# A conv and a low-rank feed-forward in one kernel: the x front end of the first group starts two sections in, and its operands are made in the order of their use

## The chip, the cores and the metric

The kernel runs on one core of a Trainium2 chip. The core has a matrix engine (TensorE, PE in the profile), two engines for element-wise work (VectorE, DVE, and ScalarE, ACT), GpSimd (POOL) and an engine that here only starts transfers (SyncE, SP). They run side by side, each through its own list of instructions in a fixed order, and meet at semaphores: an instruction that waits holds up all that stands behind it on its engine. The metric is the device time of one execution in microseconds. Times of single instructions come from one execution that the hardware profiler recorded.

## What is computed

For 32 samples of 128 channels by 2048 positions, a grouped convolution of 9 taps with a context term, then a linear layer of 2048 by 2048 with a bias and a low-rank addition per sample, and the input added to all of it:

```python
out = lax.conv_general_dilated(x, weight, window_strides=(STRIDE,), padding=[(PAD, PAD)], dimension_numbers=('NCH', 'OIH', 'NCH'), feature_group_count=GROUPS)
ctx = jnp.einsum('nd,od->no', c, c_weight)
out = out + ctx[:, :, None] + bias[None, :, None]
...
y = jnp.einsum('bsd,od->bso', x, weight) + bias
A = lora_A[adapter_idx]
Bw = lora_B[adapter_idx]
lo = jnp.einsum('bsr,bor->bso', jnp.einsum('bsd,brd->bsr', x, A), Bw) * LORA_SCALE
return y + jnp.where(use_lora, lo, jnp.zeros((), dtype=y.dtype))
...
x = x + _L0_ffn_ref(_L0_cond_ref(x, cond_128, L0_cond_weight, L0_cond_c_weight, fside_S_0), L0_ffn_weight, L0_ffn_bias, L0_ffn_lora_A, L0_ffn_lora_B, L0_ffn_lora_start_indices)
```

## The kernel before

**The two phases.** Samples 0 and 1 are worked on in f32 while the weights come in, as 16 quads of 1 MB (`first_quad(j)` on TensorE, 16 matmul records each). Quads 0 to 7 give the first half of the output columns, quads 8 to 15 the second; `lora_first(0)` and `lora_first(1)` end the halves, and `evict_first(0)` and `evict_first(1)` on DVE take the results out of the four PSUM banks. As a quad goes by, DVE and ACT turn it into the blocks that the other 30 samples use: the linear layer runs there as a product of 2 x 2 blocks in seven multiplications, with each operand split into a high and a low f16 part. For quad j, `high_w1(j)` (ACT) and `low_w1(j)` (DVE) split three of the blocks, `sum_w(j)` (DVE, in place, after TensorE has used the quad) makes the sums, `high_w2(j)` (ACT) and `low_w2(j)` (DVE) split those. SP stores both to memory (`store_wo_a`, `store_wo_b`), from where the blocks are loaded again. The scale of a half has to be known first: `bound_w` and `w_max` for the first, `sum_w` on ACT (not DVE's function of that name) for the second, a reduction over partitions on POOL, then `w_scale(p)` on DVE.

**The groups.** The other samples come in seven groups of four (G = 0 to 6) and one of two. A group has 28 sections, t = 0 to 27; in each TensorE does one `product(G, p, i, pr)`: 24 big matmuls, operand i = 0 to 6 of sample pair pr = 0 or 1, in the order t = 14 p + 2 i + pr. An operand is made by `high_op(G, pr, i)` on ACT and then `low_op(G, pr, i)` on DVE; four of the seven need a sum first, `y_sum(G, pr, which)` on DVE. DVE takes each product out with `evict_slot`, one section behind, and `evict_extra` takes two more low-rank pieces. `stack_t` (DVE), `transpose_t` (TensorE) and `copy_t` (ACT) prepare the low-rank factor.

**The front end.** While group G is multiplied, the samples of group G + 1 are convolved, in eight units of half a sample, m = 0 to 7 (`unit_at`): `combine` (DVE, 3 instructions), `high_x` (ACT, 2) and `low_x` (DVE, 2), then two `conv`s of 12 matmuls behind the products of the next two sections, each with `copy_conv` (ACT, 2) and `conv_out` (DVE, 4). An even unit begins a sample and then waits for the scale (`x_max`, POOL, `x_scales`), its `combine` stands behind `conv_out`; an odd one stands ahead of it. `shift(G)` moves this grid in group 0, where samples 2 to 5 have no front end of this kind: they are convolved in f32 in the first phase (`conv_raw`, with `copy_raw` and `sum_raw` on ACT and `transpose_raw` on DVE), sample 2 at the end of the first half, samples 3 to 5 behind the quads in `RAW_AT`.

**What sets the order.** It is written out by hand for each engine. `OP_ORDER` says in which order a pair's operands are made, so that a product can wait for a count of `op_low`. ACT and DVE have each a list for the first phase and a function `section(G, t)` for the groups. A unit stands where this says:

```python
def shift(G):
    return 1 if G == 0 else 0
def unit_at(G, t, behind):
    at = t - behind - shift(G)
    return at // 3 if at >= 0 and at % 3 == 0 and at // 3 < x_units(G) else None
```

Within a section DVE runs, in this order, `evict_slot`, `evict_extra`, `x_max`, an odd unit's `combine`, `conv_out`, an even unit's `x_scales` and `combine`, `y_scales`, `stack_t`, `low_x`, and then the operands.

Of the kernel before, what the change touches and what calls it, by code (L numbers as in the profile page):

```python
# [14 lines left out]
P = 128  # L15
# [27 lines left out]
PROD = 7  # L43
# [8 lines left out]

OP_ORDER = [[0, 1, 3, 2, 4, 6, 5], [0, 1, 3, 4, 6, 2, 5], [0, 1, 3, 6, 4, 2, 5]]
# [5 lines left out]
RAW_AT = (8, 9, 11)  # L59
# [72 lines left out]
def shift(G):  # L132

    return 1 if G == 0 else 0
# [25 lines left out]
def build(nc, xq_d, xr_d, wq_d, g_d, pack_d, la_d, lb_d, starts_d, bscr_d, wsc_d, tb_d, at_d, out_d):  # L160
    from contextlib import ExitStack

    with ExitStack() as ctx:
# [38 lines left out]
        wbound = sb("wbound", [P, 12], F32)  # L202
# [174 lines left out]
        def op_no(G, pr, i):  # L377
            return PROD * G + OP_ORDER[2 if pr else min(G, 1)].index(i)

# [26 lines left out]
        def _(sp):  # L406
# [55 lines left out]
            for j in range(QUADS):  # L462
# [15 lines left out]
                if j == 9:  # L478
                    sp.wait_ge(conv_done, 16)
                    load_x(5)  # L480
# [245 lines left out]
        def _(act):  # L726
# [30 lines left out]
            def bound_w(j):  # L757
                act.wait_ge(s_quad[j], 16)
                if j > 4:
                    act.wait_ge(wbound_ready, j - 4)  # L760
                for h in range(2):
                    ins = nc.scalar.activation(scrap_w[:, h].bitcast(BF16), quad(j)[:, 1024 * h:1024 * (h + 1)],
                                               ACT.Abs, accum_out=wbound[:, 2 * j + h - 4:2 * j + h - 3])
                ins.then_inc(wbound_ready, 1)
# [86 lines left out]
            bound_w(4)  # L851
            copy_raw(1, 2)
            bound_w(5)
            copy_raw(1, 3)
            bound_w(6)
            bound_w(7)
# [26 lines left out]
            for j in range(8, QUADS):  # L883
                if j > 8 and j - 1 not in RAW_AT:
                    high_w1(j)
                    high_w2(j - 1)
                if j in RAW_AT:
# [10 lines left out]
                if j == 10:  # L898
                    high_op(0, 0, 0)
                    high_op(0, 0, 1)  # L900
                if j == 11:
                    high_op(0, 0, 3)
                if j == 12:
                    high_op(0, 0, 2)
# [850 lines left out]
```

## Time and profile before

| | us |
|---|---|
| median of 3 runs | 1529.01 |
| lowest and highest | 1527.74, 1531.07 |
| the profiled execution | 1524.68 |
| its span, first to last instruction | 1522.9 |

| engine | busy us | share of the span |
|---|---|---|
| TensorE (PE) | 1477.8 | 97% |
| VectorE (DVE) | 1111.3 | 73% |
| ScalarE (ACT) | 502.5 | 33% |
| GpSimd (POOL) | 150.7 | 10% |

A row of the timeline has the start, the duration, the engine, the line in the kernel, the operation, what is written and read, and how many instructions are merged in the row; in brackets stands the idle time of the engine ahead of it and what ended it. Rows of an engine overlap a little, as an instruction's end lies behind the next one's start.

### The profile page before, as it was taken

To read this page: it belongs to the slowest core of one execution; us is meant where nothing else is said; L and a number is where in the kernel's file an instruction comes from. 1 tells how busy PE (TensorE), PEld (TensorE's weight loads), DVE (VectorE), ACT (ScalarE), POOL (GpSimd) and SP (SyncE) were. 2 spreads that over 40 slices of the span, in tenths; PEclk is the share of its full clock that TensorE was granted. 3 is DMA by queue.
4 is the path that set the end of the run, shared out by engine and by line. 5 is a ranking of instruction groups with operands and counts; after the bars stand their busy time and mean duration, and the time that the engine had idled before them with its cause. 6 is when DMAs were issued, how large, how long until landed. Compare 5 with 4: busy or idle time off the path is not lost.

```text
span 1522.9 us, 20461 instructions
## 1 busy us (share of the span) xinstructions
PE 1477.8 (97%) x8011; PEld 767.1 (50%) x8011; DVE 1111.3 (73%) x1751; ACT 502.5 (33%) x637; POOL 150.7 (10%) x169
## 2 busy tenths in 40 slices
PE   6998969999999999999999999999999999999998
PEld 5455624544455555555455555555455554554443
DVE  6766798777877887778877887778887887752321
ACT  3764543232322333233232333233332333220000
POOL 2512010100101000010101001010101101010000
PEclk9999989999999999999999999999999999999999
DMA  9997586675767867687767868587766867669796
GB/s 380 341 371 272 191 308 259 242 277 201 283 238 247 305 225 269 227 290 257 261 243 245 307 237 283 222 285 260 256 249 237 309 227 269 248 233 369 257 389 249
DMA packets 85167, 411.89 MB, mean 270 GB/s; under 512 B 9617, under 2 KB 10129, under 8 KB 64593
## 3 DMA queue, kind: packets, MB, share of 16 engines
q1 hardware_dynamic: 76144, 383.97, 69.0%
q0 software_dynamic: 8352, 25.47, 5.4%
q8 instruction: 64, 1.05, 0.3%
q10 hardware_dynamic: 576, 1.16, 0.2%
q14 instruction: 31, 0.25, 0.0%
HBM read 344.69 MB, written 65.88 MB: 270 GB/s over the span
## 4 chain that ended last, share of the span: by engine, by line
PE 83%; DVE 2%; issue 1%; ACT 0%; DVEq 0%; ACTq 0%
PE out_ps L1610 24%; PE out_ps L1601 24%; PE out_ps L1603 23%; PE conv_ps L1523 9%; PE out_ps L1540 2%; PE mix_ps L1600 1%; PE mix_ps L1606 0%; DVE ops L1043 0%; DVE front L1209 0%; DVE tiles L1153 0%; DVE front L1220 0%; ACT front L838 0%; DVE cv L1231 0%; DVE pmax L1174 0%; ACT ops L810 0%
## 5 line engine op out<-in xcount | busy, mean ns | idle before, releaser
L1603 PE MATMUL out_ps<-ring,ops 128*128 128x512 f16 x1632 | 618.8, 379 | 0.0
L1601 PE MATMUL out_ps<-ring,ops 128*128 128x512 f16 x1632 | 618.7, 379 | 0.0
L1610 PE MATMUL out_ps<-ring,ops 128*128 128x512 f16 x1632 | 617.9, 379 | 0.0
L1153 DVE SCALAR_TENSOR_TENSOR tiles<-out_ps,oinv,tiles 128x512 f32<-128x512 f32 x210 | 157.1, 748 | 227.1 <-PE out_ps L1540 112.4
L1610 PEld LDWEIGHTS out_ps<-ring,ops 128*128 128x128 f16 x1632 | 159.2, 98 | 193.8 <-issue 1.3
L1601 PEld LDWEIGHTS out_ps<-ring,ops 128*128 128x128 f16 x1632 | 158.9, 97 | 180.0 <-issue 0.8
L827 ACT ACTIVATE cv<-conv_ps,es 128x512 f32<-128x512 f32 x104 | 71.5, 687 | 489.0 <-PE conv_ps L1523 489.0
L1603 PEld LDWEIGHTS out_ps<-ring,ops 128*128 128x128 f16 x1632 | 158.8, 97 | 128.6
L838 ACT ACTIVATE front<-front,scl 128x1024 f16<-128x1024 f32 x104 | 113.8, 1140 | 162.0 <-DVE front L1212 157.3
L1523 PE MATMUL conv_ps<-front,g_sp 128*128 128x256 f16 x1248 | 155.7, 275 | 8.6 <-DVE front L1220 5.6
L810 ACT ACTIVATE ops<-y,scl 128x1024 f16<-128x1024 f32 x104 | 115.2, 1139 | 114.8 <-PE out_ps L1540 51.3
L1071 DVE SCALAR_TENSOR_TENSOR ops<-y,scl,ops 128x1024 f16<-128x1024 f32 x104 | 130.2, 1275 | 24.9 <-ACT ops L810 24.8
L1523 PEld LDWEIGHTS conv_ps<-front,g_sp 128*128 128x128 f16 x1248 | 122.7, 99 | 44.2 <-DVE front L1220 6.5
L1220 DVE SCALAR_TENSOR_TENSOR front<-front,scl 128x1024 f16<-128x1024 f32 x104 | 128.6, 1277 | 0.0
L634 POOL DMA_INDIRECT bsel<-b_table_scratch,row_no x64 | 69.3, 1083 | 354.6 <-PE out_ps L1540 339.7
L1227 DVE TENSOR_TENSOR cv<-cv 128x256 f32<-128x256 f32 x104 | 43.7, 420 | 79.1 <-ACT cv L828 79.1
L1600 PE MATMUL mix_ps<-a_sel,ops 128*128 128x32 f16 (+1 forms) x480 | 87.0, 181 | 13.1 <-DVE front L1066 12.1
L628 POOL PARTITION_ALL_REDUCE amax<-pmax x32 | 18.7, 584 | 791.1 <-DVE pmax L1174 697.6
L1535 PE MATMUL out_ps<-ring,ops 128*128 128x512 f32 x192 | 86.1, 610 | 3.3 <-DVE ops L1003 3.3
L1606 PE MATMUL mix_ps<-a_sel,ops 128*128 128x16 f16 (+1 forms) x480 | 83.3, 173 | 0.0
L828 ACT ACTIVATE cv<-conv_ps,ctxb,es 128x512 f32<-128x512 f32 x104 | 80.2, 771 | 0.0
L1233 DVE STREAM_TRANSPOSE y<-cv 128x512 f32<-128x512 f32 x104 | 74.0, 711 | 3.5
(170 smaller groups left out, 1304.7 us busy)
## 6 DMA issues: line engine op xcount, KB each, us to landing
ring<-w_blocks_scratch SPq DMA_DIRECT2D x105, 2048.0 KB, 8.5
tiles<-in_xr SPq DMA_DIRECT2D x124, 256.0 KB, 6.7
out<-tiles SPq DMA_DIRECT2D x124, 256.0 KB, 6.1
xq<-in_xq SPq DMA_DIRECT2D x29, 1026.5 KB, 6.5
w_blocks_scratch<-ops SPq DMA_DIRECT2D x16, 1024.0 KB, 6.6
ring<-in_wq SPq DMA_DIRECT2D x12, 1024.0 KB, 14.4
w_blocks_scratch<-ops SPq DMA_DIRECT2D x16, 768.0 KB, 5.6
front<-w_blocks_scratch SPq DMA_DIRECT2D x3, 2048.0 KB, 12.8
```

The costliest lines, as they stand in the source:

```text
L810: nc.scalar.activation(operand(G, pr, i, 0), source(G, pr, i), ACT.Identity, scale=scl[:, ycol(j):ycol(j) + 1]).then_inc(op_high[pr], 1)
L838: nc.scalar.activation(xsp[:, 0, g], comb[:, g], ACT.Identity, scale=scl[:, X0 + n:X0 + n + 1]).then_inc(xh_ready, 1)
L1071: nc.vector.scalar_tensor_tensor(operand(G, pr, i, 1), source(G, pr, i), scl[:, ycol(j):ycol(j) + 1], operand(G, pr, i, 0), ALU.mult, ALU. ...
L1153: nc.vector.scalar_tensor_tensor(tile, out_ps[:, bank(G, p, i, pr), :], oinv[:, pair_no(G, pr), p:p + 1], tile, ALU.mult, ALU.add).then_in ...
L1220: nc.vector.scalar_tensor_tensor(xsp[:, 1, g], comb[:, g], scl[:, X0 + n:X0 + n + 1], xsp[:, 0, g], ALU.mult, ALU.subtract).then_inc(xl_re ...
L1523: ins = nc.tensor.matmul(conv_ps[:, c // 2, (c % 2) * HALF_J:(c % 2 + 1) * HALF_J], g_sp[:, gp, c, g, :], xsp[:, xp, g % 2, c, :], start=( ...
L1535: ins = nc.tensor.matmul(out_ps[:, 2 * s + c, :], y_first[:, s, KH * h + k, :], quad(j)[:, at:at + CHUNK], start=(k == 0 and h == 0), stop ...
L1600: nc.tensor.matmul(t_ps(pr, i), yh, a_of(pr, i, k), start=(k == 0), stop=False)
L1601: nc.tensor.matmul(out_ps[:, bk, :], yh, w_ring[at][:, k, 0], start=(fresh and k == 0), stop=False, skip_group_check=True)
L1603: nc.tensor.matmul(out_ps[:, bk, :], yh, w_ring[at][:, k, 1], start=False, stop=False, skip_group_check=True)
L1606: ins = nc.tensor.matmul(t_ps(pr, i)[:, :, 0], yl, a_of(pr, i, k)[:, :, 0], start=False, stop=(k == KH - 1))
L1610: ins = nc.tensor.matmul(out_ps[:, bk, :], yl, w_ring[at][:, k, 0], start=False, stop=(k == KH - 1), skip_group_check=True)
```

## The change

In group 0 the whole grid of the front end starts a section later (`shift` 2 instead of 1). The samples 3 to 5 are convolved behind quads 10, 11 and 12 instead of 8, 9 and 11. Operands are made in the order in which the products want them: those of pair 0 that come last (4, 5 and 6) and the sums go from the end of the first phase into sections 1 to 3. The first eviction of the first half, and ACT's copy of sample 2, stand ahead of other work; a quarter of the first half's bound goes from ACT to DVE; two loads of samples by SP stand a little later in its list. TensorE and POOL get no new work.

The tables, and SP's list over the quads:

```diff
-OP_ORDER = [[0, 1, 3, 2, 4, 6, 5], [0, 1, 3, 4, 6, 2, 5], [0, 1, 3, 6, 4, 2, 5]]
+OP_ORDER = [[[0, 1, 3, 2, 4, 5, 6], [0, 1, 6, 2, 3, 4, 5]], [[0, 1, 3, 4, 6, 2, 5], [0, 1, 3, 6, 4, 2, 5]]]
...
-RAW_AT = (8, 9, 11)
+RAW_AT = (10, 11, 12)
...
-    return 1 if G == 0 else 0
+    return 2 if G == 0 else 0
...
                 if j == 9:
-                    sp.wait_ge(conv_done, 16)
-                    load_x(5)
...
+                if j == 11:
+                    sp.wait_ge(conv_done, 16)
+                    load_x(5)
                 if j == 12:
-                    sp.wait_ge(conv_done, 24)
-                    load_x(6)
                     blocks_written(0)
                     load_block(0)
                 if j == 13:
+                    sp.wait_ge(conv_done, 24)
+                    load_x(6)
```

ACT, in the first phase and in `section` of group 0 (in the first phase the same `high_op` calls stood behind the RAW_AT block, at j = 10 to 13):

```diff
-            bound_w(4)
+            bound_w(5, 0)
             copy_raw(1, 2)
-            bound_w(5)
+            bound_w(5, 1)
             copy_raw(1, 3)
...
+            copy_raw(2, 0)
             sum_w(15)
-            for g in range(2):
-                copy_raw(2, g)
-                sum_raw(2, g)
+            copy_raw(2, 1)
+            sum_raw(2, 0)
+            sum_raw(2, 1)
             high_w2(7)
...
+                if j == 11:
+                    high_op(0, 0, 0)
+                    high_op(0, 0, 1)
+                    high_op(0, 0, 3)
+                if j == 12:
+                    high_op(0, 0, 2)
+                if j == 13:
+                    high_op(0, 1, 0)
                 if j in RAW_AT:
...
-            high_op(0, 0, 4)
-            high_op(0, 0, 6)
             high_op(0, 1, 1)
             high_w2(15)
-            high_op(0, 0, 5)
...
                     if t == 1:
+                        high_op(0, 1, 6)
+                        high_op(0, 1, 2)
                         high_op(0, 1, 3)
-                        high_op(0, 1, 6)
                     if t == 2:
+                        high_op(0, 0, 4)
                         high_op(0, 1, 4)
-                        high_op(0, 1, 2)
+                        high_op(0, 0, 5)
+                    if t == 3:
+                        high_op(0, 0, 6)
```

DVE, in the first phase (again the operands stood behind the RAW_AT block before); its `section` changes as ACT's does, with `y_sum(0, 1, 2)` ahead of `low_op(0, 1, 2)` and `y_sum(0, 1, 4)` ahead of `low_op(0, 1, 4)`:

```diff
-            low_w2(7)
+            for s in range(2):
+                for c in range(2):
+                    evict_first(0, s, c)
             dve.wait_ge(wsum_ready, 16)
             nc.vector.tensor_reduce(pmax[:, WX + 1:WX + 2], wsum[:], AX.X, ALU.max).then_inc(pmax_ready, 1)
+            low_w2(7)
...
+                if j == 11:
+                    y_scale(0)
+                    low_op(0, 0, 0)
+                    low_op(0, 0, 1)
+                    y_sum(0, 0, 3)
+                    y_sum(0, 0, 1)
+                    low_op(0, 0, 3)
+                if j == 12:
+                    y_sum(0, 0, 2)
+                    low_op(0, 0, 2)
+                    y_sum(0, 0, 4)
+                if j == 13:
+                    y_scale(1)
+                    low_op(0, 1, 0)
+                    y_sum(0, 1, 3)
+                    y_sum(0, 1, 1)
...
+                    if j == RAW_AT[0]:
+                        y_bound(0)
+                    if j == RAW_AT[2]:
+                        y_bound(1)
                 if j == 14:
+                    low_w1(15)
                     x_max(RAW)
+                    low_w2(14)
...
-            low_op(0, 0, 4)
-            low_op(0, 0, 6)
             low_op(0, 1, 1)
             x_scales(RAW)
+            low_w2(15)
             combine(1, 0)
-            low_w2(15)
-            low_op(0, 0, 5)
```

DVE at the end of the first half, before. `y<-cv` is `transpose_raw`, `ops<-front` `low_w2(7)`, `a_sel` the low part of the low-rank factor, `tiles<-out_ps` `evict_first(0)`:

```order
L1003 STREAM_TRANSPOSE y<-cv 128x16x32 [waits ye_ready]
L1043 SCALAR_TENSOR_TENSOR ops<-front,scl,ops 128x4x512 [waits wh2_ready]
L1323 TENSOR_REDUCE pmax<-wsum 128x1 [waits wsum_ready]
L1326 SCALAR_TENSOR_TENSOR a_sel<-y,scl,a_sel 128x24x16 [waits ah_ready]
L1326 SCALAR_TENSOR_TENSOR a_sel<-y,scl,a_sel 128x24x16 x2
L1066 TENSOR_TENSOR tiles<-out_ps,tiles 128x512 [waits s_tin00,out_done]
L1066 TENSOR_TENSOR tiles<-out_ps,tiles 128x512 [waits s_tin01,out_done]
```

And the same place in the changed kernel:

```order
L1006 STREAM_TRANSPOSE y<-cv 128x16x32 [waits ye_ready]
L1069 TENSOR_TENSOR tiles<-out_ps,tiles 128x512 [waits s_tin00,out_done]
L1069 TENSOR_TENSOR tiles<-out_ps,tiles 128x512 [waits s_tin01,out_done]
L1069 TENSOR_TENSOR tiles<-out_ps,tiles 128x512 [waits s_tin02,out_done]
L1069 TENSOR_TENSOR tiles<-out_ps,tiles 128x512 [waits s_tin03,out_done]
L1331 TENSOR_REDUCE pmax<-wsum 128x1 [waits wsum_ready]
L1046 SCALAR_TENSOR_TENSOR ops<-front,scl,ops 128x4x512 [waits wh2_ready]
L1335 SCALAR_TENSOR_TENSOR a_sel<-y,scl,a_sel 128x24x16 [waits ah_ready]
```

The four evictions moved ahead of `low_w2(7)` and the a_sel step.

DVE at the start of group 0, before, from the first `evict_slot` (`tiles<-out_ps,oinv`) to the first `low_x` (`front<-front`). `ops<-y` with `op_high0` or `op_high1` is a `low_op` of pair 0 or 1, `y<-y` a `y_sum`:

```order
L1153 SCALAR_TENSOR_TENSOR tiles<-out_ps,oinv,tiles 128x512 [waits s_tin00,out_done]
L1071 SCALAR_TENSOR_TENSOR ops<-y,scl,ops 128x1024 [waits op_high1] x2
L1089 TENSOR_TENSOR y<-y 128x1024 [waits op_sum1,op_low1]
L1093 TENSOR_TENSOR y<-y 128x1024 [waits op_sum1,op_low1]
L1153 SCALAR_TENSOR_TENSOR tiles<-out_ps,oinv,tiles 128x512 [waits s_tin10,out_done]
L1220 SCALAR_TENSOR_TENSOR front<-front,scl 128x1024 [waits xh_ready,dve_chain]
```

In the changed kernel, the last twelve rows up to the first `low_x`; ahead of them stand the first two `evict_slot`, one `y_sum` and four `low_op`:

```order
L1096 TENSOR_TENSOR y<-y 128x1024 [waits op_sum1,op_low1]
L1074 SCALAR_TENSOR_TENSOR ops<-y,scl,ops 128x1024 [waits op_high1]
L1074 SCALAR_TENSOR_TENSOR ops<-y,scl,ops 128x1024 [waits op_high0]
L1156 SCALAR_TENSOR_TENSOR tiles<-out_ps,oinv,tiles 128x512 [waits evac,out_done]
L1102 TENSOR_REDUCE t_f<-mix_ps 128x16 [waits tt_done,ts_ready,t_done]
L1110 CAST t_stack<-scl 128x3
L1113 TENSOR_SCALAR t_f<-t_f,inv 128x16 [waits t_seen]
L1117 CAST t_stack<-t_f 128x48 [waits dve_chain]
L1120 TENSOR_TENSOR t_f<-t_f,t_stack 128x16 [waits dve_chain]
L1122 CAST t_stack<-t_f 128x32 [waits dve_chain]
L1125 TENSOR_TENSOR t_stack<-t_f,t_stack 128x16 [waits dve_chain]
L1223 SCALAR_TENSOR_TENSOR front<-front,scl 128x1024 [waits xh_ready,dve_chain]
```

A third `evict_slot` and a `stack_t` came ahead of the first `low_x`, and operands moved between its two sides.

DVE at unit 4 (`front<-xq` is `combine(1, 4)`), before; `tiles` by L1168 is `evict_extra`:

```order
L1209 TENSOR_TENSOR front<-xq 128x2x512 [waits xl_ready,s_xodd]
L1211 TENSOR_TENSOR front<-xq 128x2x256
L1212 TENSOR_TENSOR front<-xq 128x2x256
L1071 SCALAR_TENSOR_TENSOR ops<-y,scl,ops 128x1024 [waits op_high0]
L1153 SCALAR_TENSOR_TENSOR tiles<-out_ps,oinv,tiles 128x512 [waits s_tin12,out_done]
L1168 SCALAR_TENSOR_TENSOR tiles<-out_ps,oinv,tiles 128x512 [waits evac,lora_done]
L1220 SCALAR_TENSOR_TENSOR front<-front,scl 128x1024 [waits xh_ready,dve_chain]
```

And in the changed kernel:

```order
L1212 TENSOR_TENSOR front<-xq 128x2x512 [waits xl_ready,s_xodd]
L1214 TENSOR_TENSOR front<-xq 128x2x256
L1215 TENSOR_TENSOR front<-xq 128x2x256
L1156 SCALAR_TENSOR_TENSOR tiles<-out_ps,oinv,tiles 128x512 [waits s_tin00,out_done]
L1223 SCALAR_TENSOR_TENSOR front<-front,scl 128x1024 [waits xh_ready,dve_chain]
```

The `low_op` between `combine` and `low_x` is gone from there: it stands a section ahead of the unit now.

## Rows read from the trace of the kernel before

**Rows 1.** Windows by stage: us, then each engine's busy us (instructions), TensorE clock, DMA

```profile
121.66:222.01 100.35, 88.91 (x276) 52.49 (x276) 76.15 (x90) 51.48 (x62) 12.19 (x10) 0.94 0.75 265
222.01:243.81 21.80, 19.37 (x120) 8.89 (x120) 21.24 (x28) 9.50 (x8) 1.87 (x2) 0.87 0.88 332
...
400.00:600.00 200.00, 200.00 (x1180) 102.70 (x1179) 162.73 (x254) 68.04 (x83) 18.52 (x19) 1.00 0.74 260
...
1200.00:1400.00 200.00, 200.00 (x1133) 100.81 (x1131) 138.42 (x219) 55.74 (x70) 12.43 (x13) 1.00 0.74 265
```

**Rows 2.** Timeline of TensorE, around its idle times from 100 us on

```profile
111.46 5.42 PE L1509 MATMUL conv_ps<-y,tiles 128*128 128x256 f32 x24 [1.60 <-ACT cv L737]
121.79 8.83 PE L1535 MATMUL out_ps<-ops 128*128 128x512 f32 x16 [4.90 <-DVE tiles L1066]
...
140.84 7.03 PE L1535 MATMUL out_ps<-ops 128*128 128x512 f32 x16
...
209.67 1.03 PE L1548 MATMUL out_ps<-bsel,tt 128*128 128x512 bf16 x4
222.75 0.24 PE L1600 MATMUL mix_ps<-a_sel,ops 128*128 128x64 f16 x1 [12.05 <-DVE front L1066]
...
236.38 0.18 PE L1600 MATMUL mix_ps<-a_sel,ops 128*128 128x32 f16 x1
...
245.19 2.72 PE L1523 MATMUL conv_ps<-front,g_sp 128*128 128x256 f16 x12 [3.07 <-issue]
...
327.24 2.74 PE L1523 MATMUL conv_ps<-front,g_sp 128*128 128x256 f16 x12 [2.97 <-DVE front L1220]
...
368.35 1.48 PE L1523 MATMUL conv_ps<-front,g_sp 128*128 128x256 f16 x12 [2.59 <-DVE front L1220]
```

**Rows 3.** Timeline of ACT at the end of the first half

```profile
108.41 1.06 ACT L754 ACTIVATE cv<-ring 128x1024 bf16<-128x1024 f32 x1 [1.87 <-DMA ring<-in_wq]
...
110.65 0.67 ACT L737 ACTIVATE cv<-conv_ps,ctxb 128x512 f32<-128x512 f32 x1
```

**Rows 4.** Timeline of DVE there: `evict_first(0)` and the first step of `w_scale(1)`

```profile
119.26 2.47 DVE L1066 TENSOR_TENSOR tiles<-out_ps,tiles 128x512 f32<-128x512 f32 x4
121.66 0.14 DVE L984 TENSOR_SCALAR amax<-amax 128x1 f32<-128x1 f32 x1
```

**Rows 5.** Timeline of DVE: `evict_first(1)` and the first `low_x`

```profile
222.01 2.48 DVE L1066 TENSOR_TENSOR front<-out_ps,front 128x512 f32<-128x512 f32 x4
...
243.81 2.47 DVE L1220 SCALAR_TENSOR_TENSOR front<-front,scl 128x1024 f16<-128x1024 f32 x2
```

**Rows 6.** Waits of DVE from 121.6 to 222.1: us in total, times, longest

```profile
DVE ops L1032 <- PE out_ps L1535: 7.7, 2, 4.9
DVE ring L1032 <- PE out_ps L1535: 4.9, 1, 4.9
...
DVE ops L1071 <- ACT ops L810: 3.7, 3, 1.3
```

**Rows 7.** Timeline of POOL: the reductions over partitions behind `y_bound(0)` and `y_bound(1)`

```profile
143.12 0.36 POOL L628 PARTITION_ALL_REDUCE amax<-pmax  x1 [0.53 <-DVE pmax L1050]
185.82 1.25 POOL L628 PARTITION_ALL_REDUCE amax<-pmax  x1 [42.34 <-DVE pmax L1050]
```

**Rows 8.** Groups by line, 222 to 260 us: busy us, mean ns, idle before

```profile
L1071 DVE SCALAR_TENSOR_TENSOR ops<-y,scl,ops 128x1024 f16<-128x1024 f32 x8 | 9.9, 1278 | 0.2 <-ACT ops L810 0.2
...
L1153 DVE SCALAR_TENSOR_TENSOR tiles<-out_ps,oinv,tiles 128x512 f32<-128x512 f32 x4 | 3.0, 746 | 0.9 <-PE out_ps L1610 0.9
```

**Rows 9.** Window over one `stack_t` and its neighbour's end: us, DVE's busy us (instructions)

```profile
251.49:252.81 1.32, 1.18 (x8) 1.00 0.00 0
```

**Rows 10.** Timeline of DVE at unit 4: the `low_op` behind `combine`

```profile
323.39 1.28 DVE L1071 SCALAR_TENSOR_TENSOR ops<-y,scl,ops 128x1024 f16<-128x1024 f32 x1 [3.30 <-ACT ops L810]
```

**Rows 11.** Timeline of ACT at unit 4: `high_x`, then the `high_op`

```profile
320.13 2.19 ACT L838 ACTIVATE front<-front,scl 128x1024 f16<-128x1024 f32 x2 [2.49 <-DVE front L1212]
322.22 1.13 ACT L810 ACTIVATE ops<-y,scl 128x1024 f16<-128x1024 f32 x1
```

More of the change, by code:

```diff
@@ L201, in build @@
         inv = sb("inv", [P, COLS], F32)
[L202 removed]
+        wbound = sb("wbound", [P, 11], F32)
         wsum = sb("wsum", [P, 16], F32)
@@ L755, in sum_w, with bound_w @@
                                          accum_out=wsum[:, 2 * (j - 8) + h:2 * (j - 8) + h + 1]).then_inc(wsum_ready, 1)
[L757 to L764, printed above, removed]
+            def bound_w(j, h):
+                if h == 0:
+                    act.wait_ge(s_quad[j], 16)
+                    if j > 5:
+                        act.wait_ge(wbound_ready, j - 5)
+                ins = nc.scalar.activation(scrap_w[:, h].bitcast(BF16), quad(j)[:, 1024 * h:1024 * (h + 1)], ACT.Abs,
+                                           accum_out=wbound[:, 2 * j + h - 5:2 * j + h - 4])
+                if h == 1:
+                    ins.then_inc(wbound_ready, 1)
             def high_w1(j):
@@ L850, in _ @@
             copy_raw(1, 1)
-            bound_w(4)
+            bound_w(5, 0)
             copy_raw(1, 2)
-            bound_w(5)
+            bound_w(5, 1)
             copy_raw(1, 3)
-            bound_w(6)
-            bound_w(7)
+            for j in (6, 7):
+                for h in range(2):
+                    bound_w(j, h)
             for j in range(8):
@@ L1302, in _ @@
             w_max(3)
-            for g in range(GROUPS):
-                transpose_raw(1, g)
-            dve.wait_ge(wbound_ready, 4)
+            transpose_raw(1, 0)
+            transpose_raw(1, 1)
+            w_max(4)
+            transpose_raw(1, 2)
+            transpose_raw(1, 3)
+            dve.wait_ge(wbound_ready, 3)
             settle()
@@ L1328, in _ @@
             ins.then_inc(al_ready, 1)
-            for s in range(2):
-                for c in range(2):
-                    evict_first(0, s, c)
             w_scale(1)
@@ L1340, in _ @@
             for j in range(8, QUADS):
-                if j > 8 and j - 1 not in RAW_AT:
+                if 8 < j < 15 and j - 1 not in RAW_AT:
                     low_w1(j)
                     low_w2(j - 1)
+                if j == 11:
[14 more added lines that the diff above has]
+                    y_sum(0, 1, 1)
                 if j == 15:
@@ L1354, in _ @@
                     transpose_raw(n, 3)
-                if j == RAW_AT[0]:
-                    y_bound(0)
-                if j == 10:
-                    y_scale(0)
-                    low_op(0, 0, 0)
-                    low_op(0, 0, 1)
-                if j == 11:
-                    y_bound(1)
-                    y_sum(0, 0, 3)
-                    y_sum(0, 0, 1)
-                    low_op(0, 0, 3)
-                if j == 12:
-                    y_sum(0, 0, 2)
-                    low_op(0, 0, 2)
-                    y_sum(0, 0, 4)
-                    y_scale(1)
-                if j == 13:
-                    low_op(0, 1, 0)
-                    y_sum(0, 1, 3)
-                    y_sum(0, 1, 1)
+                    if j == RAW_AT[0]:
+                        y_bound(0)
+                    if j == RAW_AT[2]:
+                        y_bound(1)
                 if j == 14:
+                    low_w1(15)
                     x_max(RAW)
+                    low_w2(14)
             for s in range(2):
@@ L1421, in section @@
                     if t == 1:
-                        low_op(0, 1, 3)
                         low_op(0, 1, 6)
                         y_sum(0, 1, 2)
+                        low_op(0, 1, 2)
+                        low_op(0, 1, 3)
+                    if t == 2:
+                        low_op(0, 0, 4)
                         y_sum(0, 1, 4)
-                    if t == 2:
                         low_op(0, 1, 4)
-                        low_op(0, 1, 2)
+                        low_op(0, 0, 5)
+                    if t == 3:
+                        low_op(0, 0, 6)
                     if t == 5:
```

11 lines of the change are left out of this document (1 added, 10 removed).

## The prediction

> **What bounds the kernel now.** I read the busy time of each engine by stage first, then TensorE's timeline around its idle times, then VectorE (DVE) and ScalarE (ACT) around the same moments. From 400 us on TensorE is busy without a gap: the stretch shown has 200.00 of 200.00 us, and the four that follow it up to 1400 us read the same [rows 1]. No edit touches the groups after the first, so whatever the change does has to come out of the first 370 us, and there out of TensorE's idle times. The reader is to see six of them after 100 us: 1.60 and 4.90 us around the end of the first half of the weights, 12.05 us ahead of the first product of group 0, 3.07, 2.97 and 2.59 us ahead of three convs [rows 2]. (One more, of under a microsecond, I leave out.) After some of them the clock had fallen too: after 4.90 us a quad (16 matmul records) took 8.83 us where one without idle ahead of it took 7.03; after 3.07 and 2.97 us a conv took 2.72 and 2.74 us, after 2.59 us it took 1.48 [rows 2]. The first three are work at the granted 1.2 GHz, the others at 2.4.
>
> **Part 1: the end of the first half.** ACT's `copy_raw(2, 0)` stood behind `sum_w(15)`, which waited until 108.41 for a load and held it until 110.65 [rows 3]; TensorE waited 1.60 us for that copy. Now the copy stands ahead, at about 106.5, right behind the conv's first 12 matmuls. The wait of 1.60 goes. DVE's `evict_first(0)` stood behind `low_w2(7)` and the a_sel step, and began at 119.26 [rows 4]. Now it stands behind the two transposes alone: the second copy can still start only at 110.65, its transpose ends at 112.1, the four evictions take 2.4 us, to 114.5. TensorE's conv ends at 111.46 + 5.42 - 1.60, that is 115.2, so the 4.90 us go as well, and with them the slow clock (8.83 - 7.03 = 1.8 us). The bound's move to DVE (`w_max(4)`) and SP's two later loads I book at nothing: `w_max(4)` lies where DVE waited for ACT's copies of sample 1, beside ACT's other bounds, and uncovered it would hold the first quad by its own length, some 2 us; the load of sample 5 still stands a whole quad and a sample's convs ahead of its use. TensorE alone would then end the first phase 1.6 + 4.9 + 1.8 = 8.3 us sooner, at 210.7 - 8.3 = 202.4 (its last row before the long idle starts at 209.67 and takes 1.03) [rows 2].
>
> **Part 2: the second half of the weights.** The 12.05 us end when DVE reaches `evict_first(1)` at 222.01 [rows 5], so DVE decides. From `w_scale(1)` at 121.66 to there are 100.35 us: 76.15 busy [rows 1], about 1.0 of steps between dependent small operations, so 77.2 of work and 23.1 of waits for other engines. The change leaves the same instructions in this stretch, only in another order, so the 77.2 stay. It shifts both ends:
> The start. From 114.5: `low_w2(7)` waits for ACT, whose `high_w2(7)` now comes behind two copies and two sums that start at 110.65, so it begins at 114.9 and takes 2.3; the a_sel step 1.6; `w_scale(1)` begins at 118.75, not 121.66.
> The waits. 7.7 + 4.9 = 12.6 us of the 23.1 are `sum_w` waiting for TensorE to finish a quad, because the three samples' convs stand between quads [rows 6]. Now quads 8 to 10 follow each other and TensorE is ahead of DVE from 122 on; these 12.6 go. Most waits for the copies and high parts of ACT go too, since DVE comes later than ACT there; I keep 1.1 for `low_w1(8)`, 1.3 in four small ones for `low_w2`, 1.1 for `low_w2(12)`. The operand steps keep their hop (DVE sum, ACT high part, DVE low part): three waits, 3.7 us [rows 6], and a fourth, for `low_op(0, 1, 0)`, is new, as `y_scale(1)` now stands right ahead of it: 5.0. New is also that `y_scale` follows `y_bound` at once, so that DVE waits for POOL's all-reduce, twice; before, that lay under other work. Bounds: with DVE idle the all-reduce took 0.36 us, beside DVE's two-input sums 1.25 [rows 7]. As DVE itself is the one that waits, I take the short one with its two hand-overs, 0.75 each, 1.5 in all; the long one would add 1.8. The Trainium skill (page SBUF — State Buffer, section "SBUF: two separate sides") calls the port pair that VectorE shares with GpSimd an exclusive lock; by it the all-reduce meets no lock here, and the two rows agree. Sum of the waits: 1.1 + 1.3 + 1.1 + 5.0 + 1.5 = 10.0.
> So `evict_first(1)` starts at 118.75 + 77.2 + 10.0 = 206.0 instead of 222.01: **16.0 us sooner**. It can't be sooner than TensorE's 202.4; if each of the eleven kept waits were half as long again it would be 211. Convs 3 to 5 wait for ACT's copies, which wait for DVE's transposes: some 0.4 us for TensorE, hidden, as TensorE then still waits about 3.6 us for DVE. The long idle of 12.05 shrinks to about 4; the clock will still fall, as it did after 4.90, so I book no gain for that.
>
> **Part 3: the head of group 0.** With E for the start of `evict_first(1)`, DVE now reaches the first `low_x` at E + 21.8 (243.81) [rows 5]. In the new order it has seven `low_op` ahead of it, not six (+1.2), three `evict_slot`, not two (+0.7) [rows 8], and one `stack_t`, seven small instructions, 1.3 us [rows 9]. It waits more for ACT: 1.3 where `low_op(0, 1, 2)` directly follows its `y_sum`, 1.2 where `low_op(0, 0, 4)` has ACT's two `high_x` in front, 0.3 for `low_w2(15)`, less the 0.3 there is now: +2.5. So E + 27.5, and the conv 1.4 later, E + 28.9. TensorE has four products to do first instead of three: two took 222.75 to 236.38, a third to 242.1 [rows 2], hence E + 0.7 + 13.6 + 2 x 5.6 = E + 25.5. Idle 3.4 instead of 3.1, slow clock as before: **+0.3**. What hides the extra DVE work is the fourth product.
> Two margins become thin. `high_x(1, 1)` now shares its section (t = 5) with `copy_t`, which waits for TensorE's transpose in that section: from the same durations low_x ends about 0.6 us behind the product. `stack_t(0, 1, 0)` now stands ahead of `low_x(1, 2)` at t = 9: about 0.3. **+0.9** together; idle times that short are booked without a loss of clock, as after the 2.59 us [rows 2]. ACT's `high_op(0, 1, 4)` waits for the store of `wo_b(15)`, issued at about E + 10 and wanted at E + 20.6; ACT's queue would be held behind it, but a 1 MB store lands well inside that.
>
> **Part 4: the two later stalls.** At t = 13 and t = 19 DVE's `low_op` (323.39, after 3.30 us of waiting) [rows 10] waits for ACT's `high_op`, which ACT starts at 322.22, behind the two `high_x` from 320.13 [rows 11]. Behind that `low_op` are queued two evictions and the `low_x` that the conv waits for. With the front end a section later, units 4 and 6 fall on t = 14 and t = 20, where no `low_op` stands. Then the chain from the end of the conv ahead is 1.4 (ACT's copy) + 2.2 (`conv_out`) + 0.7 + 2.4 (`combine`) + 0.7 (an eviction) + 1.3 + 0.1 = 8.8, at t = 20 with `y_scales` 10, against two products, 10.6 or more. The stalls go: 2.97 + 1.3 of slow clock (2.74 against 1.48), and 2.59: **-6.9**.
>
> **Sum.** -16.0 + 0.3 + 0.9 - 6.9 = -21.7 us. The profiled execution took 1524.68 us (span 1522.9), so 1503.0; the median of the runs, 1529.01, lies 4.3 above it, and the same difference gives **1507.3 us**.
>
> **Rivals.**
> (a) The two later stalls stay. Their chain may be too long by itself, not by the `low_op`. Against it: between 400 and 1400 us the same chain runs with no `low_op` in its section, and TensorE has no gap [rows 1]. For it: at t = 20 only 0.6 us are spare. Then -21.7 + 6.9 = -14.8, 1514.
> (b) The hops cost more, E is 211, because ACT's queue is tightly interleaved with copies, sums and high parts: -16.7, 1512.
> (c) DVE's waits all but vanish and TensorE's 202.4 decides: -25, 1504.
> (d) The work is only moved: DVE is over 95% busy from 222 to 244 (21.24 of 21.80, [rows 1]), and what the second half gains is waited for again within group 0. It needs 20 us of new idle there; the sums above show 5. No change, 1528 to 1530.
> (e) Slower. The front end of group 1 is finished a section later: `y_sum(1, 1, 3)` and its low part go to t = 26, beside `conv_out`, some 7.9 us of DVE in a section of 5.3, after 8.9 at t = 25 with `x_max`. By my sums DVE enters group 1 about 3 us behind and the first `low_x` there is 0.5 us early. If the lag passes that point and isn't worked off, every one of group 1's eight units stalls as units 4 and 6 do now, 8 x 4.3 = 34 us: +13, 1542. Against it: from 400 us DVE has a fifth of its time free (162.73 of 200.00) [rows 1], so a lag of 3 us is gone in three or four sections.
>
> **Chances.** Forecast 0.62, (a) 0.14, (b) 0.10, (c) 0.07, (d) 0.03, (e) 0.04. A measurement of this kernel tells about 0.2%, 3 us, from no change. Faster 0.93, same 0.03, slower 0.04. The forecast's own range is 1503 to 1511; with (c) inside and (a) and (b) reached, 1501 to 1515; (d) and (e) are left out.
>
> **What would show it.** Around 115 us the second-half quads start without idle, the first quad at 7.0 us; `evict_first(1)` starts near 206 and TensorE's idle ahead of it is about 4; the first group-1 conv still waits about 3.4; no conv between 300 and 370 waits over 1 us; the gain is complete there and the rest of the trace only shifted. Wrong would be an E above 211, a wait of 2 us or more at units 4 or 6, or any idle in group 1.

## The result, and the profile after

The changed kernel took 1505.66 us, median of four runs (1504.64 to 1506.37), beside 1528.89 for the kernel before: a ratio of 0.9846 (95% interval 0.9829 to 0.9863), 23.2 us less. The forecast was 1507.3, 21.7 less. The profiled execution took 1505.44 us, its span 1503.6.

Four marks of the traces carry the reading: **L**, the start of ACT's `sum_w(15)`, when the load of quad 15 has landed; **W**, the first step of `w_scale(1)`; **E**, the start of `evict_first(1)`; and the end of the span. ACT's timeline of the changed kernel has L at 110.86, not 108.41 as in [rows 3], and further down the high part of quad 11, which waits for a store:

```profile
106.58 0.69 ACT L737 ACTIVATE cv<-conv_ps,ctxb 128x512 f32<-128x512 f32 x1
110.86 1.06 ACT L754 ACTIVATE cv<-ring 128x1024 bf16<-128x1024 f32 x1 [3.59 <-DMA ring<-in_wq]
113.10 0.67 ACT L737 ACTIVATE cv<-conv_ps,ctxb 128x512 f32<-128x512 f32 x1
...
145.32 1.58 ACT L773 ACTIVATE ops<-ring,scl 128x1536 f16<-128x1536 f32 x1 [0.98 <-DMA w_blocks_scratch<-ops]
```

DVE's timeline has `evict_first(0)`, W, the low part of quad 11, E and the first `low_x` (before: [rows 4, 5]):

```profile
114.44 2.45 DVE L1069 TENSOR_TENSOR tiles<-out_ps,tiles 128x512 f32<-128x512 f32 x4
120.98 0.15 DVE L987 TENSOR_SCALAR amax<-amax 128x1 f32<-128x1 f32 x1
146.93 1.82 DVE L1025 SCALAR_TENSOR_TENSOR ops<-ring,scl,ops 128x1536 f16<-128x1536 f32 x1 [2.30 <-ACT ops L773]
210.33 2.48 DVE L1069 TENSOR_TENSOR front<-out_ps,front 128x512 f32<-128x512 f32 x4
237.42 2.47 DVE L1223 SCALAR_TENSOR_TENSOR front<-front,scl 128x1024 f16<-128x1024 f32 x2
```

TensorE's timeline answers to [rows 2]. The wait of 1.60 us became one of 2.84, with slow clock behind it (5.49 us for 12 records of which 12 ahead of it took 2.76), since the second copy still stands behind the late load; the 4.90 us are gone, quads 8 and 9 run through without idle (14.30 us; the granted clock is 0.94 up to 126 us and 1.00 behind it). The 12.05 us ahead of the first product are 3.48, the third product starts at 223.96, and the first group-1 conv waits 3.52:

```profile
108.22 2.76 PE L1518 MATMUL conv_ps<-y,tiles 128*128 128x256 f32 x12
113.82 5.49 PE L1518 MATMUL conv_ps<-y,tiles 128*128 128x256 f32 x12 [2.84 <-ACT cv L737]
119.10 14.30 PE L1544 MATMUL out_ps<-ops 128*128 128x512 f32 x32
...
206.78 0.81 PE L1557 MATMUL out_ps<-bsel,tt 128*128 128x512 bf16 x3
211.07 0.20 PE L1609 MATMUL mix_ps<-a_sel,ops 128*128 128x64 f16 x1 [3.48 <-DVE front L1069]
...
223.96 0.18 PE L1609 MATMUL mix_ps<-a_sel,ops 128*128 128x32 f16 x1
...
238.80 2.21 PE L1532 MATMUL conv_ps<-front,g_sp 128*128 128x256 f16 x12 [3.52 <-issue]
```

All of TensorE's waits from 225 to 420 us (total, times, longest) are that one and a small one: the 2.97 and 2.59 us at units 4 and 6 are gone:

```profile
PE conv_ps L1532 <- issue: 3.5, 1, 3.5
PE conv_ps L1532 <- DVE front L1223: 0.2, 1, 0.2
```

DVE's waits from 118 to 216 us; no line names TensorE any more, as two did in [rows 6]:

```profile
DVE ops L1074 <- ACT ops L811: 5.0, 4, 1.3
DVE ops L1025 <- ACT ops L773: 3.7, 3, 2.3
DVE ops L1046 <- ACT ops L781: 2.9, 6, 1.0
DVE amax L987 <- POOL amax L628: 1.0, 2, 0.5
```

### The profile page after: what moved, and what is told of

It reads as the page before. It is cut to its first block, busy times and chain, and to the rows that moved or that the text cites. A ratio compares the mean times of both kernels' runs of the same rounds, so it can differ in the third digit from the quotient of the medians.

```text
span 1503.6 us, 20395 instructions
## 1 busy us (share of the span) xinstructions
PE 1472.1 (98%) x7949; PEld 766.4 (51%) x8011; DVE 1113.2 (74%) x1752; ACT 500.7 (33%) x633; POOL 151.2 (10%) x169
## 3 DMA queue, kind: packets, MB, share of 16 engines
q8 instruction: 64, 1.05, 0.3%
## 4 chain that ended last, share of the span: by engine, by line
PE 73%; issue 1%; DVE 1%; ACT 0%; DVEq 0%
PE out_ps L1619 21%; PE out_ps L1610 21%; PE out_ps L1612 21%; PE conv_ps L1532 8%; PE out_ps L1549 1%; PE mix_ps L1609 1%; PE mix_ps L1615 0%; DVE tiles L1156 0%; DVE ops L1074 0%; ACT ops L811 0%; PE mix_ps L1564 0%; DVE front L1223 0%; DVE y L1092 0%; DVE front L1214 0%; DVE front L1215 0%
```

## The experiments

The marks of every trace, taken from the same rows as above (us; medians of all runs of that kernel). The gain is the median of the kernel before in the runs beside it, less this one: that kernel took 1528.89 us beside the changed kernel's first runs and 1526.13 to 1528.34 beside the others, so kernels of different rows are compared by their gains, and steps of 1 or 2 us by their marks (the changed kernel itself has gains 1.1 apart):

| kernel | L | W - L | E - W | end - E | median | gain |
|---|---|---|---|---|---|---|
| before | 108.41 | 13.25 | 100.35 | 1300.9 | 1528.89 | |
| control_before | 110.17 | 13.23 | 100.10 | 1300.6 | 1526.93 | 0.9 |
| changed | 110.86 | 10.12 | 89.35 | 1293.3 | 1505.66 | 23.2 |
| control_after | 109.67 | 10.11 | 88.79 | 1293.4 | 1503.54 | 24.3 |
| half1_back | 110.01 | 13.15 | 92.64 | 1293.3 | 1510.27 | 17.6 |
| raw_back | 107.91 | 10.11 | 97.56 | 1293.3 | 1514.54 | 12.4 |
| shift_back | 108.44 | 10.11 | 88.94 | 1309.5 | 1519.63 | 8.2 |
| order_back | 109.60 | 10.11 | 88.50 | 1292.0 | 1502.79 | 23.3 |
| bound_back | 110.36 | 10.12 | 89.06 | 1294.4 | 1505.28 | 21.6 |
| half1_early | (W 116.41) | | 91.04 | 1293.3 | 1500.76 | 26.2 |
| head_late_ops | 111.41 | 10.11 | 88.86 | 1293.5 | 1505.70 | 21.2 |
| head_stack | 111.08 | 10.11 | 88.64 | 1287.8 | 1500.00 | 26.1 |
| both_stack | (W 115.57) | | 90.82 | 1288.7 | 1495.66 | 30.5 |
| max_late | (W 115.45) | | 88.78 | 1287.5 | 1493.47 | 34.9 |

Where W stands in place of L, ACT came to quad 15 after its load and no longer shows when it landed.

**The two kernels again.** No edit.

> The kernel before, unaltered. Its first trace came from an execution of 1524.68 us, 4.2 under the median of 1528.89. Theory: the executions differ in when the last loads of the first half of the weights land, and the first trace shows an early one (in it ACT waited 1.87 us for quad 15, until 108.41). Then a new trace shows ACT's sum_w(15) starting at 109 to 111 and a span of 1524 to 1529. Rival: the 4 us lie elsewhere, in the clock at the start or spread over the groups; then sum_w(15) starts at 108.4 again whatever the span is.

> The changed kernel, unaltered: 1505 to 1506 us. In its first trace sum_w(15) on ACT started at 110.86, after 3.59 us of waiting for the load of quad 15, 2.45 us later than in the trace of before, and w_scale(1) started at 120.98 instead of the forecast 118.75. Theory: chance of that execution. A new trace shows another landing, and w_scale(1) and evict_first(1) move with it, one for one. Rival: the edited order itself brings the load late; then sum_w(15) starts at 110.5 to 111 again and evict_first(1) at 210.

ACT's timeline in control_before:

```profile
110.17 1.06 ACT L754 ACTIVATE cv<-ring 128x1024 bf16<-128x1024 f32 x1 [3.92 <-DMA ring<-in_wq]
```

and in control_after:

```profile
109.67 1.06 ACT L754 ACTIVATE cv<-ring 128x1024 bf16<-128x1024 f32 x1 [3.32 <-DMA ring<-in_wq]
```

L moves from one execution to the next, 107.9 to 111.4 over the eleven traces that show it, later or earlier with either order; W follows it to within 0.1 us for each order. In control_after L is 1.19 us earlier than in the first trace, W 1.20 and E 1.76: the theory of chance, and not the rival's 110.5 to 111. The part of control_before's theory that L makes the executions of before differ by 4 us is not borne out: L was 1.76 us later and the span only 1.2 longer. The two traced executions of before took 1524.68 and 1525.93, where its runs go up to 1531.1; no trace shows one that long, so that part stays open.

**The end of the first half in the old order.**

```diff
-            copy_raw(2, 0)
             sum_w(15)
+            copy_raw(2, 0)
...
+            low_w2(7)
...
+            for s in range(2):
+                for c in range(2):
+                    evict_first(0, s, c)
             w_scale(1)
```

> The changed kernel with the end of the first half in the old order: ACT's copy_raw(2, 0) behind sum_w(15), DVE's evict_first(0) behind low_w2(7) and the a_sel step. All else as in the changed kernel. Theory (after the change DVE, not TensorE, sets the end of the first phase): TensorE's waits of 1.6 and 4.9 us and the slow clock come back, but only what DVE loses counts: w_scale(1) comes 0.7 to 2.9 us later and the median is 1506.5 to 1509. Rival: TensorE's path counts whole: +5 to +8, 1511 to 1514. Second rival: nothing, within 1 us of the changed kernel, since DVE is held by the load of quad 15 in both.

6.7 us slower than control_after, between the theory's 1506.5 to 1509 and the rival's 1511 to 1514: TensorE's path counts for more than the theory has it. W - L is back at 13.15 (3.0 us), and E - W is 3.9 longer. DVE's timeline shows TensorE's lateness reaching DVE after all, in `sum_w(8)`:

```profile
133.01 0.69 DVE L1035 TENSOR_TENSOR ops<-ops 128x512 f32<-128x512 f32 x1 [3.65 <-PE out_ps L1544]
```

**The convs behind quads 8, 9 and 11 again.**

```diff
-RAW_AT = (10, 11, 12)
+RAW_AT = (8, 9, 11)
```

(SP's two loads go back with it.)

> The changed kernel with samples 3 to 5 convolved behind quads 8, 9 and 11 again, and SP's loads of samples 5 and 6 back at j = 9 and 12; all else as in the changed kernel, whose two traces have 89.35 and 88.79 us from w_scale(1) to evict_first(1), that of before 100.35. Theory (the convs between the quads made DVE wait for TensorE, 12.6 us): those waits come back, DVE's waits for the all-reduce stay, the stretch takes 98 to 102 us again and the median is 1512 to 1517. Rival: the stretch got shorter because the operands come in another order and the first half ends sooner; then it takes 89 to 92 us and the median is 1503 to 1507.

E - W is 97.56, 8.8 more than in control_after and a little under the theory's 98; the median, 1514.54, is inside. (The traced execution took 1510.69.) DVE's waits from 116 to 216 us have TensorE in them again, but for 9.8 us, not 12.6:

```profile
DVE ring L1034 <- PE out_ps L1543: 4.9, 1, 4.9
DVE ops L1034 <- PE out_ps L1543: 4.9, 1, 4.9
```

**The front end one section in again.**

```diff
-    return 2 if G == 0 else 0
+    return 1 if G == 0 else 0
...
+                        low_op(0, 0, 6)
-                    if t == 3:
-                        low_op(0, 0, 6)
```

> The changed kernel with the front end of group 0 one section in again, not two; the operand (0, 0, 6) goes with it from section 3 to section 2 on ACT and DVE, since the first conv_out overwrites what it is made from. All else as in the changed kernel. Theory (the low_op between combine and low_x makes the two later stalls): TensorE waits again ahead of the convs of units 4 and 6, about 3.0 and 2.6 us, the first followed by slow clock, +6.9; the first group-1 conv waits 3.5 to 4.5 (+0.5 at most). 1512 to 1513. Rival: the stalls went because the start of group 0 is earlier or its operands come in another order; then no wait over 1 us at units 4 and 6, and 1505 to 1507.

The 5.6 us at units 4 and 6 came back as expected, but the whole is 16.1 us, not the 6.9 to 7.4 of the theory. TensorE's waits from 225 to 420 us:

```profile
PE conv_ps L1530 <- issue: 6.9, 1, 6.9
PE conv_ps L1530 <- DVE front L1222: 5.6, 2, 3.0
PE mix_ps L1562 <- DVE t_f L1101: 2.8, 1, 2.8
```

ACT's timeline shows what my reading had missed: the first `high_x` overwrites what `evict_first(1)` left in `front`, and waits for its store to land, until E + 15.9:

```profile
223.42 2.19 ACT L839 ACTIVATE front<-front,scl 128x1024 f16<-128x1024 f32 x2 [8.77 <-DMA out<-front]
```

Behind it on ACT stands the `high_op` of operand (0, 1, 6), and DVE's timeline has the wait for that:

```profile
226.68 1.28 DVE L1073 SCALAR_TENSOR_TENSOR ops<-y,scl,ops 128x1024 f16<-128x1024 f32 x1 [6.64 <-ACT ops L811]
```

In the changed kernel the same `high_x` stands a section later, behind three operands, starts at 227.51 (E + 17.2) and waits for nothing.

**The operands' old order, with the shift kept.**

```diff
+            low_op(0, 0, 4)
+            low_op(0, 0, 6)
             low_op(0, 1, 1)
...
+            low_op(0, 0, 5)
```

(and sections 1 and 2, and ACT's list, as they were.)

> The changed kernel with the operands' old order and places from evict_first(1) on: (0, 0, 4), (0, 0, 6), (0, 0, 5) ahead of section 0, then (0, 1, 3), (0, 1, 6) and both y_sums in section 1, (0, 1, 4), (0, 1, 2) in section 2. The front end stays two sections in, the convs behind quads 10 to 12. E is the start of evict_first(1); the changed kernel has its first low_x at E + 27.1 and its end at E + 1293.3 to 1293.4, the kernel before at E + 21.8 and E + 1300.6 to 1300.9. Theory (the shift needs the new order little: the same operands stand ahead of the first low_x, only their hops differ): low_x at E + 25.5 to 28.5, the end at E + 1292 to 1295, the median 1503 to 1507. Rival (the order matters as much as the shift: the first products wait for their operands where DVE makes three others first): a wait of 1 us or more at products 1 to 3 of group 0, the end at E + 1296 or more, 1507 to 1511.

The theory: the first `low_x` stands at E + 25.79, the end at E + 1292.0, 1.4 us sooner than in the changed kernel. With the old order the shift saves 8.7 us behind E (1300.7 to 1292.0); the new order on top of it costs 1.4 by the marks, so that 7.4 are left. The runs show no difference (gains 23.3, and 23.2 and 24.3 for the changed kernel). For the new order from E on, which the title names beside the shift, no gain is shown.

**The bound on ACT again.**

```diff
-            w_max(4)
...
-            dve.wait_ge(wbound_ready, 3)
+            dve.wait_ge(wbound_ready, 4)
```

> The changed kernel with the whole bound of the first half of the weights on ACT again (no w_max(4) on DVE); all else as in the changed kernel. The forecast booked this edit at nothing. In the changed kernel's traces the first quad starts at 37.26 and 37.34, in those of before at 37.57 and 37.72. Theory: the first quad starts 0.2 to 0.4 us later and the median stays within 1 us of the changed kernel's 1503.5, as the load of quad 15 comes later than either. Rival: the head of the kernel decides when the loads are issued, and 0.5 to 2 us of the gain over the forecast come from here; then 1505 or more.

1505.28, between the two medians of the changed kernel: no difference shown, though by the letter it misses the theory's 1 us around 1503.5 and meets the rival's 1505. The marks speak against the rival: the first quad starts at 37.28, no later than in the changed kernel (0.2 us more idle ahead of it, 3.32 for 3.12, and no more), L, W and E lie between those of the two traces of the changed kernel, and the 1.0 us more lies behind E, where the first group-1 conv waits longer (last section).

**Copies ahead of the load.**

```diff
             copy_raw(2, 0)
-            sum_w(15)
             copy_raw(2, 1)
+            high_w2(7)
+            sum_w(15)
```

(on DVE the a_sel step goes behind `w_scale(1)`.)

> The changed kernel, with ACT's copy_raw(2, 1) and high_w2(7) also ahead of sum_w(15), and on DVE low_w2(7) ahead of the reduction over the 16 sums, and the a_sel step behind w_scale(1) and one transpose. In the changed kernel's traces w_scale(1) starts 10.1 us behind the start of ACT's sum_w(15), which waits for the load of quad 15. Theory (two copies, a high part and all that hangs on them are queued behind one load that they don't need): with the load at 109.7, evict_first(0) starts at 110.5 instead of 113.2, w_scale(1) at 116.3 instead of 119.8; the a_sel step of 1.7 then lies behind it and covers a wait of 1.1: evict_first(1) comes 2.5 to 3.5 us sooner and TensorE's wait of 1.6 to 2.8 us ahead of sample 2's last conv goes. 1500 to 1501. Rival: something else sets the end of this stretch, such as the store that ACT's high_w2(7) waits for; then under 1 us.

1500.76, a gain of 26.2: 1.9 and 3.0 us more than the changed kernel's two, near the theory. W comes as forecast, E only in part: it is at 207.45, 1.1 us sooner than in control_after (208.57) and not 2.5 to 3.5, as the a_sel step now lies behind W and the waits from there to E are no shorter. (The traced execution took 1502.56.) DVE's timeline has `evict_first(0)` at 111.14 and W at 116.41, and ACT's `sum_w(15)` no longer waits for the load:

```profile
111.14 2.44 DVE L1069 TENSOR_TENSOR tiles<-out_ps,tiles 128x512 f32<-128x512 f32 x4
...
116.41 0.15 DVE L987 TENSOR_SCALAR amax<-amax 128x1 f32<-128x1 f32 x1 [0.50 <-POOL amax L628]
```

**Operands behind the first low_x, in two steps.** First the operands alone:

```diff
                     if t == 2:
                         low_op(0, 0, 4)
-                        y_sum(0, 1, 4)
-                        low_op(0, 1, 4)
-                        low_op(0, 0, 5)
                     if t == 3:
+                        y_sum(0, 1, 4)
+                        low_op(0, 0, 5)
                         low_op(0, 0, 6)
+                        low_op(0, 1, 4)
```

(ACT's list likewise, and (0, 1, 5) from section 5 to 7.)

> The changed kernel, with two operands of group 0 later: (0, 0, 5) and (0, 1, 4), its y_sum too, go from section 2 to section 3, behind the first low_x, and (0, 1, 5) from section 5 to 7, on ACT and DVE. Theory (3.7 us of operands that no product wants yet stand ahead of the first low_x, which the first group-1 conv waits for): low_x starts at E + 23.4 instead of E + 27.1, TensorE's idle of 3.5 us ahead of that conv shrinks to under 0.5 and the slow clock behind it goes. 1498 to 1501. Rival: DVE is only late elsewhere; waits of the same size turn up at the next units, and the median stays within 1 us of 1503.5.

Half of the theory held: `low_x` at E + 23.57, and the conv starts after 0.2 us of idle. The time did not get shorter (end at E + 1293.5). TensorE's timeline has the wait a section later, at a transpose:

```profile
244.20 0.22 PE L1564 MATMUL mix_ps<-eye,t_stack 128*128 128x128 bf16 x1 [3.92 <-DVE t_f L1102]
```

It waits until `stack_t` of the other pair has read its piece of `mix_ps`. In the second step `stack_t` stands ahead of `conv_out`:

```diff
+                if (G, t) == (0, 4):
+                    stack_t(0, 0, 1)
                 for behind, odd in ((2, 0), (3, 1)):
                     k = unit_at(G, t, behind)
```

> As head_late_ops, in which the wait of 3.5 us ahead of the first group-1 conv went and one of 3.9 came at TensorE's transpose of pair 0, which waits for the first instruction of DVE's stack_t of pair 1; that one stood behind evict_slot and conv_out in section 4, held up by the moved operands. Here stack_t(0, 0, 1) stands ahead of conv_out in section 4, and (0, 1, 4) with its y_sum goes to the end of section 4. All else as in head_late_ops. Theory (that one place took the gain): DVE reaches stack_t at E + 29.0 instead of E + 33.5, TensorE needs it at about E + 29.9, so both waits are under 0.5 us and the slow clock behind them goes; the end at E + 1288 to 1290 and 4 to 5.5 us off the changed kernel, 1499 to 1501. Rival: DVE has too much work in the first six sections, the wait moves on to unit 1 or to the products; end at E + 1292 or more and 1502 to 1506.

The end at E + 1287.8, 5.6 us sooner than in the changed kernel, and 1500.00: the theory in what it gains. One wait is left where both were to be under 0.5; TensorE from 225 to 420 us:

```profile
PE conv_ps L1536 <- issue: 1.6, 1, 1.6
```

**Both, and one step more.** both_stack is the sum of half1_early and head_stack; max_late moves one more step of DVE (and others to make room for it, as its text says):

```diff
                     low_w1(15)
-                    x_max(RAW)
                     low_w2(14)
...
             sum_w(15)
+            x_max(RAW)
             low_op(0, 1, 1)
```

> half1_early (1500.76 us) and head_stack together. Theory: the one ends with evict_first(1), the other begins there, so the gains add: half1_early less 4 to 5.5, 1495 to 1497. Rival: they share the same slack of DVE and the sum is 1 to 2 us only, 1498 to 1500.

> both_stack (1495.66 us), with x_max of the first group-1 sample on DVE, 2.3 us, behind evict_first(1) and sum_w(15), not ahead; to make room for it ahead of the first low_x, operand (0, 0, 4), 1.3 us and a wait of 1.0, goes from section 2 to 3 on ACT and DVE, and stack_t(0, 0, 1) from section 4 to 3, ahead of operand (0, 0, 6). In both_stack TensorE has no wait from the first product to 1400 us, and 3.5 us ahead of that product, where it waits for DVE's evict_first(1). Theory (that wait is DVE's work alone, and x_max is the one step there that nothing wants so early): E comes 2.3 us sooner, the wait ahead of the first product falls to about 1.2, none comes in its place, 1493 to 1494. Rival: the all-reduce behind x_max, or DVE's later sections, take it back as a wait at the first group-1 conv or at the transposes: 1495 to 1497.

1495.66, a gain of 30.5 where half1_early has 26.2 and head_stack 26.1: the two add, and the rival's 1498 to 1500 is out. TensorE's only wait from 200 to 1400 us in both_stack:

```profile
PE mix_ps L1613 <- DVE front L1070: 3.5, 1, 3.5
```

and in max_late:

```profile
PE mix_ps L1610 <- DVE front L1069: 1.7, 1, 1.7
PE conv_ps L1533 <- issue: 1.3, 1, 1.3
```

1493.47, a ratio of 0.9775 (0.9760 to 0.9790) to before. E came 2.2 us sooner as the theory has it; of the rival there is a wait of 1.3 us at the conv.

## Why the forecast held, step by step

The change between the marks, from the two traces of each kernel: -3.1 from L to W, -11.2 from W to E, -7.4 behind E, together -21.7. The forecast had -2.9, -13.1 and -5.7. That the sum is so close is luck in part: two steps missed in opposite directions, by 1.9 and 1.7 us. The runs show 23.2 and 24.3, which is 1.5 and 2.6 more than the marks explain; that stays open. Between the two first traces the gain is only 19.2 (1524.68 to 1505.44), as L came 2.45 us later in the second; the 4.3 us that the forecast put between trace and median did not hold for the changed kernel, whose trace lies 0.2 under its median.

- **Part 1.** W - L was to be 10.34 (118.75 - 108.41) and is 10.1. What failed is that I took "the second copy can still start only at 110.65" as a time and not as a distance from a load: with L at 110.86, TensorE's conv ended at 119.1, not 115.2, after a longer wait than the one removed. With L at 109.67 the quads started at 115.74, and with L at 108.44 (shift_back) there was no such wait and they started at 114.74. half1_early shows that nothing but the order ties that copy to the load. While the load is under way the DMA engines are full: windows of 5 us of the changed kernel from 95 to 110 us have a DMA share of 1.02 to 1.05 and 409 to 420 GB/s. The Trainium skill (page DMA: Bandwidth & Descriptors, section "Where 436 GB/s comes from") puts the ceiling of the 16 ports at 435.2 GB/s; the rows stay just under it.
- **The bound and SP's loads at nothing.** For the bound nothing else was shown (bound_back). The loads were not tried alone.
- **Part 2.** The work was right: 76.07 us busy from W to E, and 76.15 before. The hops were right (5.0). Of the 12.6 us of waits that were to go, all did, but 2.8 were put down to the wrong edit. They are the wait in `sum_w(8)`, ahead of which no conv of samples 3 to 5 stands; DVE's timeline before has:

```profile
130.66 0.69 DVE L1032 TENSOR_TENSOR ops<-ops 128x512 f32<-128x512 f32 x1 [2.81 <-PE out_ps L1535]
```

  This one hung on the late end of the first half: half1_back brings it back (3.65), raw_back only the other two (4.9 each). The waits were 12.4, not 10.0: the step that failed is "1.1 for `low_w1(8)`" as the only wait of that kind. The wait of `low_w1(11)`, 2.30, came on top: ACT's high part of quad 11 now stands behind a conv's copy and then waits for a store (0.98 here, 2.82 in control_after), issued by SP at 133.20 beside the results of the first half. The operands' new places between the quads were undone in no run. The all-reduces were cheaper than booked, two DVE waits of 0.48 for POOL's 0.36 and 0.35:

```profile
154.03 0.36 POOL L628 PARTITION_ALL_REDUCE amax<-pmax  x1 [11.85 <-DVE pmax L1053]
188.24 0.35 POOL L628 PARTITION_ALL_REDUCE amax<-pmax  x1 [33.86 <-DVE pmax L1053]
```

  By the Trainium skill's rule (page SBUF — State Buffer, section "SBUF: two separate sides") an instruction that takes the port pair which DVE and GpSimd share holds it for its whole length, so a DVE that waits holds none; these rows agree.
- **TensorE's floor, 202.4.** Wrong as a floor. The idle ahead of the first product is 3.48 or 3.49 us in every kernel with the new places of the convs but max_late, however early TensorE started: its convs wait for ACT's copies, those for DVE's transposes (0.5 us in the changed kernel, 2.1 in control_after); where it was late instead (half1_back), they waited 0 and DVE waited for it, 3.65. So the two came to the first product 3.5 us apart, and rival (c) had no room in these runs; why the distance is just that was not tried.
- **Part 3.** `low_x` at E + 27.1 for 27.5, the conv at E + 28.5 for 28.9, idle 3.52 for 3.4: held. "+0.9" was +0.2, a margin that I priced as lost. Two gains were not booked: the idle of under a microsecond that I left out is gone (a transpose that waited 0.7 us for `stack_t`), and the first two products took 12.89 us instead of 13.63, with less of them at the slow clock. By itself the latter gains nothing, since the conv waits for DVE; what counts is that it starts at E + 28.5.
- **Part 4.** Held: both stalls are gone and shift_back brings them back at 5.6 us. The step was incomplete: the shift also moves the first `high_x` past a store, which with the new order at one section in costs more than the stalls (16.1 us in all, 8.7 with the old order).
- **Rivals.** (a) and (d): no. (b): E was 210.3 and 208.6, near its 211, by the load and the store, not by the hops. (The eleven waits it speaks of are twelve by the prediction's own list; the sum is the same.) (e): no; control_after's window from 420 to 1400 us has TensorE busy throughout, and DVE free for a quarter of it:

```profile
420.00:1400.00 980.00, 980.00 (x5678) 502.78 (x5677) 747.19 (x1212) 304.22 (x388) 81.16 (x87) 1.00 0.73 261
```

## What to carry to other kernels

Measure a step by its distance from what releases it, not by its time in one execution: two executions of one kernel had their last load 1.2 us apart, and all behind it moved along. When work is put behind a wait, ask who waits for the next thing on that engine: operands moved off one wait made another of the same size, until the small step that somebody wanted was put first. And a grid that is shifted takes along every wait of its steps, stores included.

## What the runs showed of the hardware beyond that

An idle of the same length left TensorE's clock at either level: ten traces have 3.48 or 3.49 us of it ahead of the first product, and in the 11 us behind it the granted clock was 0.73 to 0.86 in eight (a stretch of it at 1.2 GHz, the rest at 2.4) and 1.00, 2.4 GHz throughout, in two (bound_back and head_stack). After 3.48 us the window from 205 to 225 us has a granted clock of 0.91 in the changed kernel (last but two columns: clock, DMA share, GB/s):

```profile
205.00:225.00 20.00, 16.47 (x96) 7.32 (x96) 19.61 (x24) 5.45 (x4) 4.29 (x3) 0.91 1.03 375
```

and after 3.49 us of it, of 1.00 in bound_back:

```profile
205.00:225.00 20.00, 16.46 (x111) 7.73 (x111) 19.16 (x24) 5.03 (x5) 4.28 (x3) 1.00 1.03 380
```

In bound_back the full clock bought nothing: TensorE came to the first group-1 conv sooner and waited 5.2 us for it instead of 3.5, and the end lies 1.0 us further behind E. For head_stack what it is worth was not tried; both_stack, with the same order behind E and 0.74, ends 0.9 us later behind E.
